# A graph network kernel in which SyncE fetches one chunk of every sixth unit instead of every eighth, into four spare buffers

### What is the reference?

```python
h = jnp.maximum(_layernorm(x, axis=-1), 0.0)
# _L0_gnn_ref: two weighted convolutions with four relations
for r in range(W.shape[0]):
    mask = (edge_type == r).astype(x.dtype)[:, None]
    m = m + mask * (xj @ W[r])            # xj = x[src]
m = m * edge_weight[:, None]
out = jax.ops.segment_sum(m, dst, num_segments=x.shape[0])   # + x @ root + bias
...
x = x + _L0_gnn_ref(h, edge_index, edge_type_4, edge_weight, ...)
h = jnp.maximum(_layernorm(x, axis=-1), 0.0)
# _L1_gnn_ref
msgs = edge_weight[:, None] * x[row]
agg = jax.ops.segment_sum(msgs, col, num_segments=x.shape[0])
x = x + agg @ W.T + b
```

### Which lines change?

`SE` goes from 8 to 6, so that a pass has `NO = NU // SE` = 16 such units, in place of 12; `SF` says with which of them a pass begins (the first pass leaves out number 0). The spare buffers go from two to four, with one semaphore each that counts through all passes. The pieces of 16 rows are laid out ahead by `single_plan`: piece b of fetch j is issued in SP's iteration 6j - 8 + 6b/8 or later, at most three pieces (48 rows) to an iteration; the chunk is used in unit 6j + 5. Before, piece b was issued in iteration 8j - 2 + b and the chunk used in unit 8j + 7.

```diff
-SE = 8
+SE = 6
+SB = 4
+SF = (1, 0, 0)
+MOST = 3
...
-        spare = sb("spare", [P, 2, D])
+        spare = sb("spare", [P, SB, D])
...
-        s_single = [[sem(f"s_single{r}{b}") for b in range(2)] for r in range(3)]
+        s_single = [sem(f"s_single{b}") for b in range(SB)]
...
         def by_sp(r, u):
 
-            return u % SE == SE - 1 and (r > 0 or u >= SE)
+            return u % SE == SE - 1 and SF[r] <= u // SE < NO
...
         def single_number(r, j):
 
-            return r * NO + j - 1
+            return sum(NO - SF[p] for p in range(r)) + j - SF[r]
 
         def single_buffer(n):
 
-            return spare[:, n % 2, :]
+            return spare[:, n % SB, :]
...
                 n = single_number(r, u // SE)
-                so_far = len(range(n, single_number(r, 0 if r else 1) - 1, -2))
-                eng.wait_ge(s_single[r][n % 2], 16 * P * so_far)
+                eng.wait_ge(s_single[n % SB], 16 * P * (n // SB + 1))
...
-                    elif n > 1:
-                        r0, j0 = divmod(n - 1, NO)
-                        u = j0 * SE + SE - 1
-                        if r0 == 0:
+                    if n >= SB:
+                        p, i = [(p, i) for p in range(r + 1) for i in range(SF[p], NO if p < r else j)][-SB]
+                        u = i * SE + SE - 1
+                        if p == 0:
                             eng.wait_ge(s_half, 2 * u + 2)
                         else:
-                            eng.wait_ge(s_agg, (r0 - 1) * NU + u + 1)
+                            eng.wait_ge(s_agg, (p - 1) * NU + u + 1)
...
                     for k in range(OB):
                         eng.dma_start(to[p + k:p + k + 1, :], table[0:1, bass.ds(found[k], row_bytes)]
-                                      ).then_inc(s_single[r][n % 2], 16)
+                                      ).then_inc(s_single[n % SB], 16)
+
+            def single_plan(r):
+
+                plan, u, done = [[] for _ in range(NU)], 3 if r == 0 else 0, 0
+                for j in range(SF[r], NO):
+                    for b in range(P // OB):
+                        early = j * SE - SE - 2 + b * SE * OB // P
+                        if max(u, early) > u or done == MOST:
+                            u, done = max(u + 1, early), 0
+                        plan[u].append((j, b))
+                        done += 1
+                return plan
+
+            plans = [single_plan(r) for r in range(3)]
 
             def singles(r, u):
 
-                if u < 2:
-                    if r > 0:
-                        single_rows(r, 0, u * P // 2, (u + 1) * P // 2)
-                else:
-                    j, part = divmod(u + 2, SE)
-                    if 0 < j < NO:
-                        single_rows(r, j, part * P // SE, (part + 1) * P // SE)
+                for j, b in plans[r][u]:
+                    single_rows(r, j, b * OB, (b + 1) * OB)
```

### Where does the old version spend its time?

How to read it: one execution, slowest core, us unless ns; L and a number is a source line. 1 busy time by engine, 2 the same in 40 slices (tenths; PEclk the granted TensorE clock), 3 DMA queues, 4 the chain that set the end, 5 groups by cost and what they waited for, 6 DMA issues and landing times.

```text
span 5845.2 us, 45081 instructions
## 1 busy us (share of the span) xinstructions
PE 3180.8 (54%) x11399; PEld 2536.4 (43%) x11399; DVE 1416.0 (24%) x5039; ACT 439.5 (8%) x1183; POOL 4396.9 (75%) x4662
## 2 busy tenths in 40 slices
PE   3766666666666544444444444444444444444444
PEld 3655555545455433333333333334444444444443
DVE  7433333333333222222212222221111111111111
ACT  5111111111111000000000000000000000000000
POOL 7777777777777677777777777777777777777777
PEclk7877787787887655555555555555555555555555
DMA  6222222222222222222222222222222222222222
GB/s 172 81 74 73 72 74 73 75 73 72 75 72 72 62 61 59 61 60 59 61 61 59 60 61 59 61 59 59 61 61 59 61 61 60 59 61 61 59 60 58
DMA packets 272642, 391.51 MB, mean 67 GB/s; under 512 B 85491, under 2 KB 185368, under 8 KB 272376
## 3 DMA queue, kind: packets, MB, share of 16 engines
q0 software_dynamic: 148928, 305.30, 20.2%
q1 hardware_dynamic: 123448, 83.30, 4.7%
HBM read 336.92 MB, written 51.34 MB: 66 GB/s over the span
## 4 chain that ended last, share of the span: by engine, by line
POOL 74%; issue 24%; PE 1%; DMA 1%; DVE 0%; ACT 0%; POOLq 0%; DVEq 0%
POOL rows L535 74%; DMA rows<-table,idx 1%; PE bank L927 0%; PE bank L867 0%; PE bank L845 0%; PE bank L860 0%; PE bank L875 0%; PE bank L876 0%; DMA table<-st 0%; DMA table<-sums 0%; DMA st<-in_src_dram 0%; PE bank L968 0%; PE bank L899 0%; POOLq L67 0%; ACT st L605 0%
## 5 line engine op out<-in xcount | busy, mean ns | idle before, releaser
L535 POOL DMA_INDIRECT rows<-table,idx x4590 | 4331.5, 944 | 1419.2 <-issue 1394.3
L968 PE MATMUL bank<-win,rows 128*128 128x48 f32 x6204 | 1842.8, 424 | 1983.7 <-DMA rows<-table,idx 1963.6
L968 PEld LDWEIGHTS bank<-win,rows 128*128 128x128 f32 x6204 | 1496.0, 317 | 2334.5 <-DMA rows<-table,idx 2313.8
L927 PE MATMUL bank<-win,rows 128*128 128x192 f32 x3104 | 864.9, 410 | 638.3 <-DMA rows<-table,idx 492.6
L927 PEld LDWEIGHTS bank<-win,rows 128*128 128x128 f32 x3104 | 604.1, 230 | 850.3 <-DMA rows<-table,idx 672.1
L1171 DVE TENSOR_TENSOR acc<-acc,bank 128x48 f32 x1173 | 237.9, 203 | 1111.2 <-PE bank L845 963.1
L1290 DVE TENSOR_SCALAR win<-iota,key,sw_col 128x192 f32<-128x192 f32 x1563 | 502.0, 391 | 19.0 <-PE bank L860 16.8
L665 ACT ACTIVATE tile_T<-acc 128x128 f32<-128x128 f32 x196 | 60.4, 309 | 2909.6 <-DVE acc L1171 2909.6
L1233 DVE TENSOR_SCALAR idx<-src_col 128x16 int32<-128x16 int32 x98 | 18.5, 191 | 862.0 <-PE bank L968 862.0
L845 PE MATMUL bank<-sums,W1s 128*128 128x192 f32 (+1 forms) x784 | 219.9, 447 | 0.4 <-ACT sums L713 0.4
L1320 DVE TENSOR_TENSOR bank<-bank,rel 128x384 f32<-128x384 f32 x392 | 218.7, 558 | 1.4 <-issue 0.9
(11 more groups left out here) (118 smaller groups left out, 1164.0 us busy)
## 6 DMA issues: line engine op xcount, KB each, us to landing
rows<-table,idx POOLq DMA_INDIRECT x4590, 2.5
spare<-table SPq DMA_DIRECT2D x4480, 0.5 KB
table<-st SPq DMA_DIRECT2D x146, 256.0 KB, 2.4
x_rows<-table SPq DMA_DIRECT2D x49, 128.0 KB
x_rows<-in_x_dram SPq DMA_DIRECT2D x48, 128.0 KB
h_rows<-table SPq DMA_DIRECT2D x48, 128.0 KB, 2.2
out_dram<-st SPq DMA_DIRECT2D x48, 128.0 KB, 2.1
acc<-in_x_dram SPq DMA_DIRECT2D x13, 448.0 KB, 7.5
```

The costliest lines, as they stand in the source:

```text
L535: eng.indirect_dma_start(out=rows[:, slot, :], out_offset=None, in_=table[:, :], in_offset=bass.IndirectOffsetOnAxis(ap=idx[:, slot:slot + ...
L927: ins = eng.matmul(half_ps[v % 2 * 2 + h][:, q % 2 * RW:(q % 2 + 1) * RW], chunk_rows(0, u, q * CG + k), wide[:, v % 2, q * CG + k, :], st ...
L968: ins = eng.matmul(agg_of(u, v, q)[:, q * W:(q + 1) * W], chunk_rows(r, u, q * CG + k), window[:, slot, :], start=(k == 0), stop=(k == n - 1))
```

### How fast was the old version?

| what | value |
|---|---|
| median of 3 runs | 5848.19 us (5847.99 to 5848.39) |
| the profiled execution: its own time, span | 5847.03 us, 5845.2 us |
| GpSimd (POOL) busy | 4396.9 us (75%) |
| TensorE matmul (PE) busy | 3180.8 us (54%) |
| VectorE (DVE) busy | 1416.0 us (24%) |
| ScalarE (ACT) busy | 439.5 us (8%) |
| packets, DMA queue of GpSimd's gathers | 148928, 305.30 MB, 20.2% of 16 engines |
| packets, DMA queue of SP | 123448, 83.30 MB, 4.7% of 16 engines |
| indirect gathers from the tables | 4590 |
| SP's row copies of 0.5 KB | 4480 |

### Did it help?

Change in run time: -0.24%.

| | before | after |
|---|---|---|
| median, 16 runs each | 5848.15 us (5846.41 to 5849.82) | 5833.75 us (5833.16 to 5836.08) |
| ratio | | 0.9976, 95% interval 0.9968 to 0.9984 |
| span of the profiled execution | 5845.2 us | 5831.8 us |
| chunks fetched by SP | 35 | 47 |

The change takes 14.4 us off, a little under a quarter of a per cent. The interval of the ratio stands for 9 to 19 us. The two profiled executions are 13.4 us apart. The page of the changed kernel: its chain by engine, its costliest group and its row copies, and after them TensorE's waits for gathered rows, which answer to the earlier trace rows.

The account below looks back on a forecast made before the run. GpSimd, issuing one indirect gather for each chunk of 128 rows, was taken to bound the kernel. Removing 12 gathers at 1.25 us saves 15.0 us: 5848.2 - 15.0 = 5833.2 us, range 5830.5 to 5839.0.

Parts of the forecast that it names:

- The main cause: GpSimd's gathers in all three passes: 12 go to SP at about 1.25 us each, 15.0 us off.
- The two waits where a pass hands over to the next: Waits at the two handovers between passes, 11.8 and 8.8 us, claimed to stay.
- With nothing given back: On GpSimd's path, each chunk handed to SP saves a full gather, about 1.25 us, with no loss elsewhere.
- SP's load: SP's queue: 1536 more copies; 48 take 18.1 us plus register loads against about 20 us a unit; store buffers absorb it.
- The way to a slower kernel that was named: Catch-up bursts delay table stores, then ScalarE, TensorE, GpSimd: 10 us a pass, about 5863 us; chance of slower 0.03.

### Why was the prediction right, and which step of it missed?

**The main cause: right in kind and nearly in size.** The prediction was that GpSimd's gathers bound the kernel in every pass at about 1.25 us each, 0.94 busy and 0.30 of issue, so that 12 fewer give 15.0 us. Measured were 14.4 us, 1.20 us a gather, 5833.75 us where 5833.2 was forecast; the runs can't tell 14.4 from 15.0. The two waits where a pass hands over to the next stayed as forecast, 12.2 and 8.5 us after 11.8 and 8.8. The gain is the number of gathers: with the four buffers and the early pieces but the old 35 fetches the kernel took 5848.61 us, no different from before, and with 47 fetches but two buffers and late pieces it took 5833.88 us, the whole gain.

A rule of the Trainium skill bears on such a move: DMA: Bandwidth & Descriptors, section Issuing engines are not separate DMA queues, has it that all queues end in the same 16 DMA engines, so that issuing from several engines "will only save the time on the sequencer it takes to initiate the DMA". The trace agrees: the DMA engines moved as many bytes as before (391.51 and 391.74 MB), and what was saved is GpSimd's 1.25 us of issuing. The section calls that time usually small beside the DMA itself; here it is half of the 2.5 us that a gather takes to land, and since GpSimd issues one gather after the other, it is what bounds the kernel.

**"With nothing given back": not quite.** The second and third pass gave 4.90 and 5.02 us for four gathers each, as reckoned, the first only 3.26 us. 0.64 us of that is a gather at 247.94 us that waited for TensorE, and 0.41 us one at 106.90 us, before SP's first row copy, which the copies can't have caused. The other 0.7 us have no wait beside them: most of it lies before 400 us in single gathers that were busy up to 1.05 us in place of 0.94, and why is open. With 47 fetches but two buffers and late pieces the first pass gave its full four gathers, 4.89 us, but the two medians are 0.1 us apart, so what the bursts cost in time isn't shown. All of it is near the limit of what the timed runs resolve.

**SP's load: the step that missed.** The prediction set a burst of 48 row copies, 18.1 us and its register loads, against a unit of about 20 us, and held that the two store buffers would absorb it. The size was nearly right: an iteration with such a burst took 21.1 us from store to store, 18.6 us of it copies. But 20 us is GpSimd's unit. At the start of the first pass, where GpSimd is units ahead, TensorE catches up at 10.3 us a unit, and SP took twice as long: ScalarE waited 21.0 us for its stores between 120 and 400 us, where it waited none before, and TensorE 18.6 us for ScalarE. The two buffers absorbed the first bursts, as ScalarE wrote at its old pace up to 179.5 us, but not four of them running: its next writes waited 8.1, 9.3 and 3.7 us. What saved the sum was the distance between GpSimd and TensorE, which hid all but 0.64 us; the prediction hadn't named it, so that part was luck.

**The way to a slower kernel that was named was real.** It was table stores behind the bursts, then ScalarE, TensorE and at last GpSimd. It was put at 10 us in each of three passes. It needs TensorE to run faster than GpSimd, and the traces show that only at the start of the first pass: at the start of the second SP issued 192 copies in a row, 77.5 us, and no instruction of ScalarE or TensorE waited for a store. With one chunk of every fourth unit fetched by SP (71 fetches, bursts in about ten iterations running) the kernel took 5829.34 us in place of the 5803.8 that the gathers alone would give, and GpSimd waited 26.2 us for TensorE between 120 and 400 us and never for longer than 0.3 us after that. With SP's first fetch put off until TensorE had caught up, the same density (68 fetches) gave 38.8 us less than the kernel before, measured beside it on one chip, and no such wait.

### What carries over to other kernels?

Where one engine's instruction issue sets the pace in every stretch, a change is worth the number of instructions that it takes from that engine times their spacing, and in this case how the work was buffered elsewhere added nothing. Before giving the work to a queue that also carries stores, compare a burst on it with the fastest pace at which the engines that fill those stores' buffers run in any stretch, not with the mean pace: here an iteration of 21 us met a unit of 20 us in most of the kernel and one of 10 us in a stretch of the first 250 us. A loss that is hidden at one dose (0.64 us) came out at the next (26.2 us), so a waiting pair that is new in the trace is worth a look even when the time is as forecast.

### What did the runs show of the hardware?

The spacing of the gathers did not react to the copies: 944 ns busy with 35, 47 and 71 chunks fetched by SP, and 14.7 us for 12 gathers fewer in a pass at the highest density, against 15.0 by their spacing, so in that trace 1536 copies of 512 bytes more in a pass cost about 0.3 us. SP issued a row copy every 0.39 us (48 in 18.64 us), and the loads of 16 addresses are in that. The kernel before took 5848.29 us on one chip and 5852.39 us on another, a difference of 4.1 us, more than a quarter of the change's effect, so only times measured beside each other were compared. The gathers show it: in the trace from the second chip they were busy 944.9 ns in the mean (4305.9 us over 4557) against 943.7 ns in the kernel before on the first (4331.5 over 4590), which over that many gathers is about the difference.
